# A path walk that looks up two rows at a time

**Profile.** How to read it: one execution, slowest core, us unless ns; L and a number is a source line. 1 busy time by engine, 2 the same in 40 slices (tenths; PEclk the granted TensorE clock), 3 DMA queues, 4 the chain that set the end, 5 groups by cost and what they waited for, 6 DMA issues and landing times.

```text
span 151.9 us, 3071 instructions; the slowest of 8 cores (150.6 to 151.9 us)
## 1 busy us (share of the span) xinstructions
PE 128.1 (84%) x1095; PEld 93.4 (62%) x1095; DVE 99.2 (65%) x371; ACT 60.0 (39%) x142; POOL 39.2 (26%) x110
## 2 busy tenths in 40 slices
PE   6889899999866869999888798759777786999992
PEld 1449788999655647884544466522222253999991
DVE  0684699482665866669999989854444454785552
ACT  3235274554661725538656756550000002323220
POOL 6864987886536531000000000000000001000000
PEclk9999999999999999999999999987999999699999
DMA  6499930000000000210000000000000000000001
GB/s 95 118 312 289 283 121 6 0 0 4 0 0 0 2 0 4 51 37 2 0 0 4 0 0 4 2 4 0 0 0 0 0 0 0 6 0 0 0 4 35
DMA packets 2329, 5.26 MB, mean 35 GB/s; under 512 B 978, under 2 KB 1696, under 8 KB 2058
## 3 DMA queue, kind: packets, MB, share of 16 engines
q1 hardware_dynamic: 2168, 4.81, 10.8%
q10 hardware_dynamic: 146, 0.25, 1.3%
HBM read 4.72 MB, written 0.35 MB: 33 GB/s over the span
## 4 chain that ended last, share of the span: by engine, by line
issue 46%; PE 37%; DVE 9%; ACT 2%; DMA 2%; POOL 1%; POOLq 1%; DVEq 0%
PE PS L1065 32%; DMA X<-in_x_dram 2%; PE PS L1102 2%; DVE bst L707 1%; PE PS L1174 1%; POOL PICK L499 1%; ACT XNT L511 1%; DVE mv L710 1%; PE PS L1140 1%; DVE X L860 1%; DVE QN L776 1%; POOLq L128 1%; DVE PT L717 0%; DVE qss L775 0%; PE PS L1083 0%
## 5 line engine op out<-in xcount | busy, mean ns | idle before, releaser
L1065 PE MATMUL PS<-idle 128*128 128x512 bf16 (+2 forms) x121 | 43.3, 393 | 1.5 <-POOL idle L356 1.5
L480 POOL TENSOR_TENSOR rstd<-std,less_half 128x2 f32<-128x2 f32 x5 | 3.5, 705 | 76.6 <-DVE std L713 76.6
L1065 PEld LDWEIGHTS PS<-WT,EDGE 128*64 128x64 f32 x102 | 10.0, 135 | 13.9 <-DVE WT L943 12.7
L1065 PE MATMUL PS<-WT,EDGE 128*64 128x1 f32 x102 | 13.6, 203 | 4.1 <-DVE WT L943 3.9
L961 DVE SCALAR_TENSOR_TENSOR hit<-JH,PS,FT 128x16 f32<-128x16 f32 x39 | 9.4, 241 | 11.4 <-PE PS L1065 10.4
L1065 PEld LDWEIGHTS PS<-idle 128*128 128x128 bf16 (+1 forms) x121 | 12.7, 106 | 4.9 <-issue 2.4
L943 DVE TENSOR_TENSOR_SCAN WT<-MT,PS,PT 16x65 f32<-16x65 f32 x39 | 13.5, 345 | 1.4
L941 DVE TENSOR_TENSOR MT<-WT 16x64 f32<-16x64 f32 x53 | 11.1, 209 | 4.8 <-PE PS L1065 3.6
L1065 PEld LDWEIGHTS PS<-hs,blk 128*128 128x128 f16 x39 | 3.8, 97 | 16.7 <-DVE hit L961 16.7
L1065 PE MATMUL PS<-WT,ZW 128*64 128x128 f32 (+1 forms) x108 | 12.9, 288 | 0.0
L511 ACT ACTIVATE WT<-WT 16x128 f32<-16x128 f32 (+1 forms) x27 | 8.3, 308 | 10.0 <-DVE WT L943 9.7
(11 more groups left out here) (265 smaller groups left out, 305.3 us busy)
## 6 DMA issues: line engine op xcount, KB each, us to landing
MW<-in_moe_dram SPq DMA_DIRECT2D x1, 2048.0 KB, 12.1
MW<-in_moe_dram SPq DMA_DIRECT2D x1, 1028.0 KB, 15.1
wi<-in_ffn_dram SPq DMA_DIRECT2D x1, 576.0 KB, 4.6
AR<-in_rest_dram SPq DMA_DIRECT2D x1, 258.0 KB, 2.6
X<-in_x_dram SPq DMA_DIRECT2D x2, 128.0 KB, 3.8
AF<-in_first_dram ACTq DMA_DIRECT2D x1, 243.5 KB, 4.4
cost_rows<-PT SPq DMA_DIRECT2D x2, 64.0 KB
out_dram<-XO SPq DMA_DIRECT2D x1, 128.0 KB, 1.9
```

The source lines that it names most:

```text
L480: G.tensor_tensor(rstd[:, n, t0:t1], std[:, n, t0:t1], less_half[:, 0:t1 - t0], ALU.pow).then_inc(done, 1)
L1065: return nc.tensor.matmul(o, l, r, start=start, stop=stop, **kw)
```

**Old kernel.**

| what | us |
|---|---|
| time, median of 3 runs | 153.77 (153.37 to 154.46) |
| time of the profiled execution | 153.57 |
| its span, slowest core | 151.9 |
| PE, DVE, ACT, POOL busy | 128.1, 99.2, 60.0, 39.2 |
| looks (39), first to last start | 100.7 to 120.6 |

**Computes.**

```
x = x + cross_attention(layernorm(x), ctx)        # 16 heads, masked, RMS-normed q and k
x = x + ffn(layernorm(x))                         # silu(gate) * up, down
x = x + align(small=ctx, large=layernorm(x))      # dynamic time warping, below
x = x + moe(layernorm(x))                         # 8 experts, best two

def align(small, large):                          # 77 rows, 512 columns
    D = pairwise_euclidean(small, large)
    R[i, j] = D[i, j] + min(R[i-1, j], R[i, j-1], R[i-1, j-1])
    # backtrack from (76, 511): smallest of diagonal, up, left, until (0, 0)
    expanded[j] += small[i]   for every (i, j) of the path
```

**Change tried.** Each block of scan rows has spare rows (20 of 32 were used). The change puts a second kind of entry there for the odd rows: codes adds matmuls with JOIN and BELOW that bring in the signs of the pair of blocks before and FX itself, and the scan takes the maximum with UB, a copy of the second half of the codes. FT then holds, beside each row's own entry, the entry of the row above for the odd rows. The walk looks up row 38 and then only rows 37, 35, ... 1; the odd columns in between are found at the end in one batch (odd_eq, odd_hs). ways_T moves 60 numbers a block instead of 40, in groups of 8 blocks instead of 12, and keep, which only keeps TensorE busy, has 256 columns instead of 512. GpSimd prepares JOIN, BELOW, a wider JR and SEL.

```diff
-    FB_W = 512 // (RW * NI)
+    NR = RW * NI + NI
+    FB_W = 512 // NR
+    NW = 2 * -(-NS // 2)
+    NC0 = 32 - NI
...
-    CODES = {12: 0, 15: 1, 17: 2, 20: 3} | {k: (k - 7) // 4 for k in range(23, NK, 4)}
+    CODES = {12: 0, 15: 1, 18: 2, 21: 3} | {k: (k - 8) // 4 for k in range(24, NK, 4)}
+    BELOWS = {7: 0, 8: 1, 10: 2, 11: 3} | {w: (w - 5) // 2 for w in range(13, NS, 2)}
     SIGNS = {5: 0, 6: 1, 7: 2} | {w: (w - 3) // 2 for w in range(9, NS, 2)}
-    LEFTS = {14: 0, 16: 1, 19: 2, 22: 3} | {k: (k - 9) // 4 for k in range(25, NK, 4)}
-    WAYS = {15: 0, 17: 1, 18: 2, 19: 3, 21: 4, 22: 5, 25: 6, 26: 7} | {k: (k - 11) // 2 for k in range(27, NK, 2)}
+    LEFTS = {14: 0, 17: 1, 20: 2, 23: 3} | {k: (k - 10) // 4 for k in range(26, NK, 4)}
+    WAYS = {15: 0, 16: 1, 18: 2, 19: 3, 21: 4, 22: 5, 24: 6, 25: 7} | {k: (k - 11) // 2 for k in range(27, NK, 2)}
     LOW_POOL = 5
+    LOOKS = [RF - 1] + list(range(RF - 2, 0, -RW))
...
-            step.link(G.iota(jtmp[0:1, 0:2 * CB], pattern=[[4, 2 * CB]], base=0, channel_multiplier=0, allow_small_or_imprecise_dtypes=True))
-            step.link(G.memset(JR[:, :], 0.0))
-            step.link(G.memset(JR[0:2, :], 1.0))
-            step.link(G.tensor_copy(JR[0:1, :], jtmp[0:1, 0:2 * CB]))
+            spare = JL[0:2, :, :].rearrange("p b (h m) -> p b h m", h=2)[:, :, :, NI:32]
+            step.link(G.memset(spare, -FAR))
+            step.link(G.memset(spare[0:1], 0.0))
+            jr = JR[:, :, :].rearrange("p a n -> p (a n)")
+            step.link(G.iota(jtmp[0:1, 0:4 * CB], pattern=[[0, 2], [4, 2 * CB]], base=0, channel_multiplier=0, allow_small_or_imprecise_dtypes=True))
+            step.link(G.memset(jr, 0.0))
+            step.link(G.memset(jr[0:2, :], 1.0))
+            step.link(G.tensor_copy(jr[0:1, :], jtmp[0:1, 0:4 * CB]))
...
-            step.link(G.tensor_scalar(COMB[0:HB, :], ident[0:HB, 0:HB], -1.0, None, ALU.mult))
-            step.link(G.tensor_scalar(COMB[HB:P, :], ident[HB:P, HB:P], FAR, None, ALU.mult))
+            G.memset(FX[:, 0:1], 0.0)
+            step.link(G.memset(COMB[:, :], 0.0))
+            step.link(G.memset(JOIN[:, :, :, :], 0.0))
+            step.link(G.memset(BELOW[:, :, :], 0.0))
+            halves = lambda t: t.rearrange("p (h m) -> p h m", h=2)
+            for s, f in ((0, -1.0), (1, FAR)):
+                r = slice(s * HB, (s + 1) * HB)
+                step.link(G.tensor_scalar(halves(COMB[r, :])[:, :, 0:NI], halves(ident[r, r])[:, :, 0:NI], f, None, ALU.mult))
+            for g in range(RW):
+                n = min(NC0, NI - g * NC0)
+                for s, a, f in ((0, 0, -0.5 * FAR), (1, 0, 0.5 * FAR), (1, 1, FAR)):
+                    r = slice(s * HB, (s + 1) * HB)
+                    step.link(G.tensor_scalar(halves(JOIN[r, a, g, :])[:, :, NI:NI + n], halves(ident[r, r])[:, :, g * NC0:g * NC0 + n], f,
+                                              None, ALU.mult))
+                step.link(G.tensor_copy(halves(BELOW[0:HB, g, :])[:, :, NI:NI + n], halves(ident[0:HB, 0:HB])[:, :, g * NC0:g * NC0 + n]))
...
-            for n, c in enumerate((0, HB, 32, HB + 32)):
-                step.link(G.tensor_copy(SEL[:, n * NI:(n + 1) * NI], ident[:, c:c + NI]))
+            for h in range(2):
+                for g in range(RW):
+                    c, n = g * HB + h * 32, min(NC0, NI - g * NC0)
+                    G.tensor_copy(SEL[:, h * NR + g * NI:h * NR + (g + 1) * NI], ident[:, c:c + NI])
+                    step.link(G.tensor_copy(SEL[:, h * NR + RW * NI + g * NC0:h * NR + RW * NI + g * NC0 + n], ident[:, c + NI:c + NI + n]))
...
+            def below(b):
+
+                act.wait_ge(v_ps2, b + 1)
+                copy(UB[:, :], PS[:, VB[b], 2 * CB:4 * CB]).then_inc(ub_ok, 1)
...
+            below(len(PAIRS) - 3)
             signs(len(PAIRS) - 2)
             signs(len(PAIRS) - 1)
-            for n in range((NS - 1 - OUT_LAG) // FB_W, -(-NS // FB_W)):
+            below(len(PAIRS) - 2)
+            for n in range((NS - 1 - OUT_LAG) // FB_W, -(-NW // FB_W)):
+                if (n + 1) * FB_W >= NW:
+                    below(len(PAIRS) - 1)
                 ways_out(n)
...
-                at, nw = PAIRS[b][0] * CB, PAIRS[b][1] * CB
-                dve.wait_ge(v_ps2, b + 1)
+                at, nw = PAIRS[b][0] * CB, 2 * CB
+                dve.wait_ge(ub_ok, b + 1)
                 if b:
                     dve.wait_ge(f_ok, b)
-                V.tensor_tensor_scan(FX[:, 1 + at:1 + at + nw], PS[:, VB[b], 0:nw], BS[:, 0, 0:nw],
+                V.tensor_tensor_scan(FX[:, 1 + at:1 + at + nw], PS[:, VB[b], 0:nw], UB[:, :],
                                      FX[:, at:at + 1] if b else 0.0, ALU.max, ALU.max).then_inc(f_ok, 1)
...
+                p = i // RW
+                f = FT[:, p + 2:p + 2 + NB, RW * NI + p] if i % RW else FT[:, p:p + NB, p]
+                V.scalar_tensor_tensor(hit[:, :, :], JH[:, :, :], came, bc(f.unsqueeze(2), [P, NB, 2]),
                                        ALU.is_equal, ALU.mult, accum_out=hs[:, par:par + 1]).then_inc(hit_ok, 1)
 
             with nc.allow_low_precision(reason="whole numbers below 2048, exact in float16"):
                 dve.wait_ge(came_ps, 1)
-                dve.wait_ge(fT_sb, -(-NS // FB_W))
-                for n in range(RF):
-                    i = RF - 1 - n
+                dve.wait_ge(fT_sb, -(-NW // FB_W))
+                odd = [P, NI - 1, NB, 2]
+                t = FT[:, 0:1, NI]
+                for n, i in enumerate(LOOKS):
                     if n:
                         dve.wait_ge(b_ps, n)
+                    if i == 1:
+                        V.tensor_tensor(odd_eq[:, :, :, :], bc(JH[:, :, :].unsqueeze(1), odd),
+                                        bc(PS[:, 5, 2:RF:2].unsqueeze(2).unsqueeze(3), odd), ALU.is_equal).then_inc(eq_ok, 1)
                     look(i, PS[:, 5, i + 1:i + 2], n % 2)
-            dve.wait_ge(b_ps, RF)
+                dve.wait_ge(eq_ok, 1)
+                step.link(V.tensor_tensor(odd_eq[:, :, :, :], odd_eq[:, :, :, :],
+                                          bc(bass.AP(t.tensor, t.offset, [list(t.ap[0]), [NR + 1, NI - 1], [NR, NB]]).unsqueeze(3), odd), ALU.mult))
+                V.tensor_reduce(odd_hs[:, :], odd_eq[:, :, :, :].rearrange("p i b t -> p i (b t)"), AX, ALU.add).then_inc(hit_ok, 1)
+            dve.wait_ge(b_ps, len(LOOKS) + 1)
...
+                signs_of = lambda b: SG[:, b % 2, :].rearrange("p (w r c) -> p r w c", w=2, r=RW)
+                blocks = lambda o: o.rearrange("p (w c) -> p w c", c=CB)
                 for r in range(RW):
-                    mm(PS[r * HB:(r + 1) * HB, VB[b], 0:nw], JL[:, b, :], JR[:, 0:nw], stop=False)
+                    o = PS[r * HB:(r + 1) * HB, VB[b], :]
+                    ins = mm(o[:, 0:4 * CB], JL[:, b, :], JR[:, :, :].rearrange("p a n -> p (a n)"), stop=False, skip_group_check=True)
                 for r in range(RW):
-                    s = SG[:, b % 2, :].rearrange("p (w r c) -> p r w c", w=2, r=RW)[:, r, 0:n, :]
-                    ins = mm(PS[r * HB:(r + 1) * HB, VB[b], 0:nw].rearrange("p (w c) -> p w c", c=CB), COMB[:, :], s, start=False)
+                    o = PS[r * HB:(r + 1) * HB, VB[b], :]
+                    ins = mm(blocks(o[:, 0:nw]), COMB[:, :], signs_of(b)[:, r, 0:n, :], start=False, skip_group_check=True)
+                if b:
+                    at = 1 + PAIRS[b - 1][0] * CB
+                    t = FX[:, at:at + 1]
+                    shifted = bass.AP(t.tensor, t.offset, [list(t.ap[0]), [-1, 2], [1, 2 * CB]])
+                    for r in range(RW):
+                        o = PS[r * HB:(r + 1) * HB, VB[b], :]
+                        for a in range(2):
+                            mm(blocks(o[:, 2 * a * CB:2 * (a + 1) * CB]), JOIN[:, a, r, :], signs_of(b - 1)[:, 1, :, :], start=False,
+                               skip_group_check=True)
+                    pe.wait_ge(f_ok, b)
+                    for r in range(RW):
+                        o = PS[r * HB:(r + 1) * HB, VB[b], :]
+                        ins = mm(o[:, 0:4 * CB].rearrange("p (a n) -> p a n", a=2), BELOW[:, r, :], shifted, start=False, skip_group_check=True)
                 ins.then_inc(v_ps2, 1)
...
-                mm(PS[HP:P, bank, 0:512], idle[:, 0:HP], idle[:, :], skip_group_check=True)
+                mm(PS[HP:P, bank, 0:256], idle[:, 0:HP], idle[:, 0:256], skip_group_check=True)
...
-            for w in range(max(WAYS.values()) + 1, 2 * last - 4):
+            for w in range(max(WAYS.values()) + 1, 2 * last - 2):
                 ways_T(w)
             codes(last - 1)
             codes(last)
             pe.wait_ge(ci_ok, 1)
             pe.wait_ge(c_walk, 1)
             mm(PS[:, 5, RF:RF + 1], sgn[:, :], cif[:, :]).then_inc(came_ps, 1)
-            for w in range(2 * last - 4, NS):
+            for w in range(2 * last - 2, NW):
                 ways_T(w)
 
-            for n in range(RF):
-                i = RF - 1 - n
```

(51 more changed lines are left out.)

**After the run.** Slower: a run takes 2.0% more time than it did.

The changed kernel takes 157.2 us in the median of 4 runs (156.5 to 159.11) against 153.87 us for the kernel before, run beside it: a ratio of 1.0201 (95% interval 1.0143 to 1.0258). It is slower, by 1.4 to 2.6%. That is also the execution that was profiled; its slowest core has a span of 155.3 us, 3.4 us above the 151.9 us of before.

What follows compares the result with a forecast made beforehand. The prediction took the end to be set by the unoverlapped loop of look-ups between VectorE and matmuls. It summed -9.95 + 1.5 + 0.8 + 1.7 = -5.9 us, giving 147.8 us, range 145.6 to 149.8 us.

Steps and rivals of the forecast that it cites:

- The step that failed: Among the waves: TensorE gets wider code matmuls, half the keep-alive columns; VectorE sets the pace, keeps its operations; nothing counted.
- The rival named as strongest: In the 53 waves: wider code matmuls delay each edge matmul about 0.12 us, 6.4 us in all, ending at 154.2 us; no separate chance.
- The loop of looks: VectorE's look-ups alternating with matmuls, 0.524 us apart: 20 of 39 stay in the loop, so 9.95 us go.
- The batch's three operations: Behind the loop: compare, product and reduction on 304 elements a partition, 0.45 us each, 1.5 us with hand-overs.
- Ahead of the walk: Before the first look: last two scans of FX get matmul and ScalarE copy between; two hops of about 0.4 us, 0.8 us.
- GpSimd's preparation: Before the rstd at 38.82 us: some 18 more small operations, about 4 us against 2.27 us idle, delaying the end 1.7 us.

**Why the prediction was wrong.**

It forecast 147.8 us, 5.9 us faster, and gave a chance of 0.01 to a kernel slower by over 1%; the kernel became 3.3 us slower, 9.4 us above the forecast.

**The main cause.** The change puts a copy by ScalarE between the code matmuls and VectorE's scan of FX, once in each round of four waves, and VectorE arrives first and waits: 7.1 us in all among the waves, where there was no such wait. The waves grew from 38.6 to 46.8 us. With the copies taken out and nothing else, the kernel took 149.77 us instead of the 157.04 us of the profiled execution, and the waves 39.6 us on most cores. That is within 2 us of the forecast, so this one step made most of the error; the figure includes the clock, which on six of the eight cores stayed at 1.00 in the waves once VectorE no longer waited.

**The step that failed** reads: among the waves VectorE sets the pace and keeps its operations, so nothing is counted. The operations were indeed the same, 53 minimums and 11 scans of FX among the waves. What changed is what a scan waits for. The hand-over was seen and priced at 0.4 us a hop, but only for the last two scans of FX; the same hand-over stood ahead of the 12 scans before them too. Among the waves VectorE waited for it 11 times: about 0.3 us in six rounds, 1.05 and 1.8 us in two early ones, and 0.8 us in three at half clock. The diff shows it in one line, where the scan's wait changes from the matmuls' semaphore to that of the copy. The Trainium skill, PSUM — Partial Sum Buffer, section Specifications (TRN2), says that a VectorE instruction may take at most one tensor input from PSUM. By that rule one of the two code halves has to be brought out of PSUM before the scan, by this copy or another way. No run here tried a scan with both halves in PSUM.

**Queues in order made the early rounds worse.** ScalarE's second copy of UB stood behind signs and row copies that it did not need, and the signs were held up to 1.9 us by the code matmuls. With the wide keep-alive matmuls in both, putting the copy ahead took a round of 2.04 us back to 0.90 us, but TensorE's wait for ScalarE's row copies brought 1.4 to 1.6 us in the next wave; the waves went from 43.9 us to 42.4 us on four cores and 43.3 us on four, and the kernel from 154.43 to 153.29 us. The Trainium skill, PSUM — Partial Sum Buffer, section Engine vs sequencer instructions, calls the queues of ScalarE, VectorE and GpSimd strict FIFO; the trace agrees, with the copy at 75.32 us starting after the two row copies at 74.67 and 74.98 us.

**The clock was the second part.** Half as wide keep-alive matmuls (fillers that only keep TensorE busy) and a TensorE that stood in the new waits led to half clock from about 77 to 94 us on the slowest core. With their 512 columns alone put back, the kernel took 154.43 us instead of 157.04 us, 2.6 us less. The prediction took the narrower matmuls for a relief of TensorE and nothing more. By itself the narrowing cost nothing: the kernel before took 153.63 us with it and 153.67 us without, and a stretch at 0.57 did not slow its waves on that core (0.4 us at the most on any). The Trainium skill, TensorE: Matmul & The Clock Gate, section What's actually happening, says that the clock is set by how busy TensorE has been. The windows here agree in direction: it fell to 0.50 behind the stretch in which TensorE stood waiting, and with the wider fillers in the same waits it held 1.00. Wide fillers were no safeguard everywhere: with the copy put ahead, the clock still dipped to 0.66 to 0.71 from 76 to 80 us on four cores, and those took 0.9 us longer in the waves.

**The rival named as strongest** was that wider code matmuls hold up the edge matmul by 0.12 us a wave, 6.4 us in all; no row was given for the 0.12 us. It reached for the right stage and about the right size, but not the cause: a later wave without a scan of FX takes 0.60 to 0.63 us on VectorE before and after, and with the wider code matmuls in place and the copies gone the waves take 39.6 to 39.8 us at full clock, 1 us above before. So at full clock all of TensorE's added work is worth about 1 us.

**What held.**
- The loop of looks: forecast -9.95 us, measured -9.5 us with the batch's compare (0.47 us) inside. The batch's three operations took 0.47 us each where 0.45 us was estimated. From the last look to the end only 0.6 us was added.
- Ahead of the walk, in direction only: +1.8 us where 0.8 us was forecast, for the chain of scan, matmul, copy and next scan. VectorE waited 1.46 and 1.00 us for the copies ahead of the twelfth and thirteenth scan, where it had waited 0.48 us ahead of the thirteenth alone; the forecast counted the last two scans, and the longest of these waits stands ahead of the one before them. Without the copies 0.9 us of the 1.8 us goes.
- GpSimd's preparation: the first rstd, which the rest waits for, came 1.4 us later and the first wave 2.2 us later (1.3 to 3.2 us by core) where 1.7 us was forecast. On the slowest core the clock was 0.79 from 40 to 48 us, just behind the delay; on a core whose clock stayed at 1.00 in that stretch the first wave came 1.3 us later than on the same core before. That the clock made up the difference is not shown by a run.

Held against the forecast of the slowest core: 8.2 us from the waves, 1.0 us from the stretch ahead of the walk, 0.5 us from the preparation, less 0.4 us from walk and batch, make 9.3 us, the 9.4 us but for rounding.

**What stays open.** How the 2.6 us of the clock would share out if the early waits alone were mended, with 256 columns kept. Whether a third buffer for the signs would free the early rounds was not tried.

**What to carry to other kernels.**

When a diff changes which semaphore an instruction of the pacing engine waits for, price that hand-over at every place where the instruction stands, not only at the end where it is easy to see: the engine's own operations can be unchanged while it stands still 7 us. In such a loop, try the engine's step one wave behind the copy that feeds it, and that copy ahead of whatever else its queue holds: here both together, with the wide keep-alive matmuls, gave 152.52 us, 1.1% below the kernel before, and the kernel without any copies 149.29 us. Filler matmuls may look like waste in a steady loop and be so, until a new wait leaves TensorE idle; judge them together with the waits.

**What the runs showed that was not expected.**

- Half clock on TensorE can be free, but need not be. The kernel before with narrow keep-alive matmuls had mean granted clocks of 0.921 to 0.962 by core and took 153.63 against 153.67 us. The same narrowing in the changed kernel cost 2.6 us with the copies in place. Without them the times are 149.77 against 149.29 us, a difference within their spread, though on two cores a stretch at half clock made the waves 1.5 us longer.
- A wait that is removed ahead of one engine shows up at another: with the copy put ahead, VectorE's 1.9 us less for ScalarE came with 1.2 us more for TensorE on one core (2.4 us less and 0.8 us more on a core that kept its clock).
